# Two attention stages written without hardware loops, and a new order of products in the 1024-token stage

### Which function is being tuned?

```python
def mha(x, qkv_w, proj_w, proj_b, rel_table, rel_idx):      # 4 heads of 32
    q, k, v = (x @ qkv_w.T) ...
    attn = einsum("bhnd,bhmd->bhnm", q, k) * hd ** 0.5
    attn = softmax(attn + bias[None], axis=-1)
    out = einsum("bhnm,bhmd->bhnd", attn, v)
    return out @ proj_w.T + proj_b

def tblock(x, ...):
    net = layernorm(mha(x, ...) + x, ln_g, ln_b)
    return (net @ fc1_w.T + fc1_b) @ fc2_w.T + fc2_b + net

net = tblock(window_partition(groupnorm(x), 7, 7), ...)      # block stage
net = tblock(window_partition(net, 32, 32), ...)             # 1024-token stage
return x + net
```

### Which lines change?

Three things change. The hardware loops of the block stage and of the 1024-token stage are written out, so all strips and windows are straight code. In the 1024-token stage the value product runs over two key tiles in every second step instead of one in each. The other products stand behind the transposes of their step instead of ahead of them, and almost all move to odd steps; ScalarE then reads their bank at the end of the step, and VectorE one step later (for "r" at the end of the same step). The copy of the finished attention output (att_raw) is one step earlier in the first half and behind the step's copy of the transposes.

```diff
--- before.py
+++ after.py
@@ -95,12 +95,13 @@
 KINDS = ("w", "var", "y", "k", "q", "r", "pj", "cz", "v", "o", "t")
 
 
-GRID_TURNS = [("var", 0, -1, 0), ("y", 0, -1, 0), ("w", 0, 1, 0), ("w", 1, 1, 0), ("k", 0, 1, 0),
-              ("k", 1, 1, 0), ("r", 1, -1, 0), ("pj", 1, -1, 0), ("cz", 1, -1, 0), ("q", 0, 1, 0),
-              ("var", 1, -1, 0), ("y", 1, -1, 0), ("q", 1, 1, 0), ("v", 0, 1, 0), ("v", 1, 1, 0),
+GRID_TURNS = [("var", 0, -1, 0), ("w", 0, 1, 0), ("y", 0, -1, 0), ("w", 1, 1, 0), ("k", 0, 1, 0),
+              ("k", 1, 1, 0), ("v", 0, 1, 0), ("r", 1, -1, 0), ("pj", 1, -1, 0), ("cz", 1, -1, 0),
+              ("var", 1, -1, 0), ("y", 1, -1, 0), ("q", 0, 1, 0), ("q", 1, 1, 0), ("v", 1, 1, 0),
               ("r", 0, 0, 0), ("pj", 0, 0, 0), ("cz", 0, 0, 0)]
 
-TURN_STEPS = [1, 2, 3, 4, 6, 9, 10, 12, 14, 17, 18, 19, 20, 21, 24, 26, 27, 31]
+TURN_STEPS = [1, 2, 3, 5, 7, 9, 11, 12, 13, 15, 17, 19, 21, 23, 25, 26, 27, 29]
+KT_RUN = 2
 BLOCK_TURNS = [("v", 0, UPS, 0), ("o", 0, -3, 1), ("cz", 0, -4, 2), ("t", 0, -2, 0), ("t", 1, -2, 3),
                ("k", 0, UPS, 1), ("var", 0, -4, 2), ("pj", 0, -3, 0), ("q", 0, UPS, 3), ("y", 0, -4, 2)]
 GRID_PER = {kind: 2 for kind in KINDS}
@@ -470,13 +471,7 @@
 
     def over(eng, body):
 
-        for first in range(-1, 3):
-            body(first, first // 2, first % 2)
-        pairs = (NSTRIP - 5) // 2
-        with eng.Fori(0, pairs) as i:
-            body(i * 2 + 3, i + 1, 1)
-            body(i * 2 + 4, i + 2, 0)
-        for s in range(3 + 2 * pairs, NSTRIP + 1):
+        for s in range(-1, NSTRIP + 1):
             body(s, s // 2, s % 2)
 
     with nc.Block() as block:
@@ -845,16 +840,7 @@
 
     def over(eng, body):
 
-
-
-        body(-1, -1, 1)
-        body(0, 0, 0)
-        pairs = (NWIN - 3) // 2
-        if pairs > 0:
-            with eng.Fori(0, pairs) as i:
-                body(i * 2 + 1, i, 1)
-                body(i * 2 + 2, i + 1, 0)
-        for w in range(1 + 2 * pairs, NWIN + 1):
+        for w in range(-1, NWIN + 1):
             body(w, w // 2, w % 2)
 
     def turns_at(w, s):
@@ -874,7 +860,7 @@
         n %= UNITS
         return (v, n // GROUP, n % GROUP) if there(v, NWIN) else None
 
-    O_DONE = [LAG + UNITS // 2, LAG + UNITS - UNITS]
+    O_DONE = [LAG + UNITS // 2 - 1, LAG - 1]
 
     net1_tokens = bass.AP(net1.tensor, 0, [[HW * P, HW], [TPP * P, HW // TPP], [1, TPP * P]])
 
@@ -984,18 +970,19 @@
                                           kstack[p][:, h, k * 512:(k + 1) * 512], start=True, stop=True)
                         mm.then_inc(scored, 1)
                     v, u = (w, s - 2) if s >= 2 else (w - 1, s - 2 + UNITS)
-                    for n, kind, half, at in turns_at(w, s):
-                        product(w, p, n, kind, half, at)
                     if there(v, NWIN):
                         turn_half(v, u, 0, b)
                     if there(v, NWIN):
                         turn_half(v, u, 1, b)
-                    step = value_step(w, s)
+                    for n, kind, half, at in turns_at(w, s):
+                        product(w, p, n, kind, half, at)
+                    step = value_step(w, s) if (s - LAG) % KT_RUN == 0 else None
                     if step:
-                        v, g, kt = step
+
+                        v, g, first = step
                         pv = p if s >= LAG else 1 - p
                         col = (g % 2) * QG * P
-                        if kt == 0:
+                        if first == 0:
 
                             last = v * UNITS + (g + 1) * GROUP
                             for k in range(2):
@@ -1004,11 +991,12 @@
                                 t.wait_ge(taken["v"], count(v, 1))
                             if g % 2 == 0 and positive(v * 2 + g // 2):
                                 t.wait_ge(att_copied, v * 2 + g // 2)
-                        for h in range(NH):
-                            mm = t.matmul(o_ps[HD * h:HD * (h + 1), col:col + QG * P],
-                                          vals[pv][:, kt, HD * h:HD * (h + 1)], probs_t[g % 2][:, h, kt, :],
-                                          start=(kt == 0), stop=(kt == QT - 1))
-                        if kt == QT - 1:
+                        for kt in range(first, first + KT_RUN):
+                            for h in range(NH):
+                                mm = t.matmul(o_ps[HD * h:HD * (h + 1), col:col + QG * P],
+                                              vals[pv][:, kt, HD * h:HD * (h + 1)], probs_t[g % 2][:, h, kt, :],
+                                              start=(kt == 0), stop=(kt == QT - 1))
+                        if first + KT_RUN == QT:
                             mm.then_inc(group_done, 1)
 
             over(t, body)
@@ -1054,18 +1042,6 @@
             def body(w, wh, p):
                 for s in range(UNITS):
                     b = s % 2
-                    for half in range(2):
-                        if s == O_DONE[half]:
-                            v = w - half
-                            if there(v, NWIN):
-
-                                n = count(v, half)
-                                a.wait_ge(group_done, n * (GPW // 2))
-                                if positive(n - 1):
-                                    a.wait_ge(taken["r"], n - 1)
-                                a.activation(att_raw[:, :], o_ps[:, :], ACT.Copy).then_inc(att_copied, 1)
-                    for _, kind, half, at in turns_at(w, s):
-                        read_bank(kind, half, at, p)
                     v, u = (w, s - 2) if s >= 2 else (w - 1, s - 2 + UNITS)
                     if there(v, NWIN):
                         n = v * UNITS + u
@@ -1076,6 +1052,15 @@
                                 a.wait_ge(group_done, v * GPW + g - 1)
                         a.activation(probs_t[g % 2][:, h, 0:4, qi * P:(qi + 1) * P], t_ps[:, 0, :],
                                      ACT.Copy).then_inc(pt_copied[0], 1)
+                    for half in range(2):
+                        v = w - half
+                        if s == O_DONE[half] and there(v, NWIN):
+
+                            n = count(v, half)
+                            a.wait_ge(group_done, n * (GPW // 2))
+                            if positive(n - 1):
+                                a.wait_ge(taken["r"], n - 1)
+                            a.activation(att_raw[:, :], o_ps[:, :], ACT.Copy).then_inc(att_copied, 1)
                     if there(w, NWIN):
                         n = w * UNITS + s
                         a.wait_ge(biased, n + 1)
@@ -1085,6 +1070,8 @@
                             a.wait_ge(inverted, 2 * (w - 1))
                         a.activation(probs[:, b, :], score[:, b, :], ACT.Exp, bias=row_min[:, b:b + 1], scale=-1.0,
                                      accum_out=row_sum[:, p, s:s + 1]).then_inc(exp_done, 1)
+                    for _, kind, half, at in turns_at(w, s):
+                        read_bank(kind, half, at, p)
 
             over(a, body)
 
@@ -1144,6 +1129,13 @@
                             v_.wait_ge(group_done, v * GPW + g - 1)
                         v_.tensor_copy(probs_t[g % 2][:, h, 4:8, qi * P:(qi + 1) * P],
                                        t_ps[:, 1, :].rearrange("p (k q) -> p k q", k=4)).then_inc(pt_copied[1], 1)
+
+                    for _, kind, half, at in turns_at(w, s - 1) if s else turns_at(w - 1, UNITS - 1):
+                        if kind != "r":
+                            read_bank(kind, half, at, p)
+                    for _, kind, half, at in turns_at(w, s):
+                        if kind == "r":
+                            read_bank(kind, half, at, p)
                     for half in range(2):
 
                         if s == (UNITS // 2 + 2, 2)[half] and there(w - half, NWIN):
```

### What does the profiler show before the change?

One profiled execution on the slowest core, in us unless ns is written; L12 is line 12 of the kernel. 1 busy time (PEld: TensorE's weight loads), 2 busy tenths in 40 slices (PEclk: granted clock), 3 DMA queues, 4 the chain that ended last, 5 costly groups with the idle time before them and its releaser, 6 DMA issues. The chain is left out here.

```text
span 5420.4 us, 131044 instructions
## 1 busy us (share of the span) xinstructions
PE 4967.3 (92%) x46382; PEld 3115.6 (57%) x46382; DVE 4202.2 (78%) x6648; ACT 4050.1 (75%) x6972; POOL 1011.3 (19%) x575
## 2 busy tenths in 40 slices
PE   2899999997999999999999999999999999999963
PEld 1666666664655555655555555555565555565642
DVE  5777777775887887888888888888888888888843
ACT  0666666675887787888788887887787778888864
POOL 1455555550111111110110110110111011011100
PEclk6999999998999999999999999999999999999987
DMA  6555555551111111111111111111111111111148
GB/s 222 144 145 145 145 144 144 143 130 51 46 35 41 47 35 41 46 35 41 46 35 41 46 40 39 43 41 39 42 44 39 39 42 39 41 48 35 36 203 373
DMA packets 213799, 423.94 MB, mean 78 GB/s; under 512 B 58800, under 2 KB 126896, under 8 KB 210352
## 3 DMA queue, kind: packets, MB, share of 16 engines
q1 hardware_dynamic: 195632, 359.84, 24.0%
q10 hardware_dynamic: 16400, 28.38, 1.4%
q0 software_dynamic: 1008, 25.69, 1.1%
HBM read 131.14 MB, written 77.07 MB: 38 GB/s over the span
## 5 line engine op out<-in xcount | busy, mean ns | idle before, releaser
L1133 DVE CUSTOM_DVE_ANT_0 g_score<-g_s_ps,gbias 128x1024 f32<-128x1024 f32 x1568 | 1920.4, 1225 | 568.3 <-PE g_s_ps L983 468.1
L1086 ACT ACTIVATE g_probs<-g_score,row_min 128x1024 f32<-128x1024 f32 x1568 | 1799.2, 1147 | 262.7 <-DVE row_min L1133 254.0
L967 PEld LDWEIGHTS g_t_ps<-ident,g_probs 128*128 128x128 f32 x12544 | 1470.6, 142 | 521.3 <-issue 383.8
L967 PE MATMUL g_t_ps<-ident,g_probs 128*128 128x128 f32 x12544 | 1649.3, 275 | 1.7 <-ACT g_probs_t L1077 0.9
L1145 DVE COPY g_probs_t<-g_t_ps 128x512 f32<-128x512 f32 x1568 | 1075.5, 686 | 128.2 <-PE g_t_ps L967 128.1
L1077 ACT ACTIVATE g_probs_t<-g_t_ps 128x512 f32<-128x512 f32 x1568 | 931.9, 594 | 310.8 <-PE g_t_ps L967 298.1
L983 PE MATMUL g_s_ps<-g_kstack,g_qstack 128*128 128x512 f16 x3136 | 964.1, 388 | 106.7 <-issue 96.3
L1008 PE MATMUL g_o_ps<-g_probs_t,g_vals 128*32 128x256 f32 x12544 | 1009.8, 394 | 4.9
L983 PEld LDWEIGHTS g_s_ps<-g_kstack,g_qstack 128*128 128x128 f16 x3136 | 179.2, 97 | 705.5 <-issue 589.6
L1170 POOL TENSOR_SCALAR inv_wide<-g_row_inv 128x512 f32<-128x512 f32 x98 | 146.5, 1495 | 1883.3 <-DVE g_row_inv L1155 1883.3
L1008 PEld LDWEIGHTS g_o_ps<-g_probs_t,g_vals 128*32 128x32 f32 x12544 | 249.8, 108 | 274.5 <-issue 272.6
(11 more groups left out here) (139 smaller groups left out, 5699.7 us busy)
## 6 DMA issues: line engine op xcount, KB each, us to landing
stack<-parts SPq DMA_DIRECT2D x1024, 98.0 KB
chunk<-in_x SPq DMA_DIRECT2D x49, 512.0 KB, 8.3
strip<-in_x SPq DMA_DIRECT2D x32, 784.0 KB, 5.9
net<-done_strip SPq DMA_DIRECT2D x32, 784.0 KB, 3.8
tokens<-net SPq DMA_DIRECT2D x49, 512.0 KB, 4.0
g_kstack<-g_kh SPq DMA_DIRECT2D x392, 64.0 KB, 2.0
g_kstack<-g_kl SPq DMA_DIRECT2D x392, 64.0 KB, 2.0
g_qstack<-g_qh SPq DMA_DIRECT2D x392, 64.0 KB, 2.0
```

The costliest lines, as they stand in the source:

```text
L967: mm = t.transpose(t_ps[:, k, m * P:(m + 1) * P], probs[:, b, at:at + P], c["ident"][:, :])
L1086: a.activation(probs[:, b, :], score[:, b, :], ACT.Exp, bias=row_min[:, b:b + 1], scale=-1.0, accum_out=row_sum[:, p, s:s + 1]).then_inc(e ...
L1133: v_.tensor_tensor_reduce(score[:, b, :], s_ps[:, b, :], c["gbias"][:, h, at:at + GW, :].rearrange("p r c -> p (r c)"), 1.0, 3.0e38, ALU.a ...
```

### What were the times without the change?

| | |
|---|---|
| median of 3 runs | 5424.05 us (5421.19 to 5424.82) |
| the profiled execution | 5421.97 us, span 5420.4 us |
| PE busy | 4967.3 us, 92% |
| DVE busy | 4202.2 us, 78% |
| ACT busy | 4050.1 us, 75% |
| POOL busy | 1011.3 us, 19% |
| mean granted clock of TensorE | 0.957 |

### What did the forecast say?

The prediction took TensorE to bound both attention stages. From 5424 us it took 106 and 64 us for the loops and 65 us for the order, giving 5189 us, range 5125 to 5262.

### Did it help?

Run time went down by 5.4%.

The changed kernel takes 5128.6 us (median of 4 runs, 5124.03 to 5131.29), the kernel before beside it 5422.6 us: 294 us less, a ratio of 0.9459 with a 95% interval of 0.9443 to 0.9476.

A forecast was written before the change was run, and what follows sets the result against it.

The forecast's parts named there:

- The two terms for the loops: Writing out the hardware loops saves 106 us in the 1024-token stage and 64 us in the block stage.
- the term for the order: 1024-token stage: pairing value groups saves 102 us over 784 pairs, of which 65 us is taken.
- The kernel is bounded by TensorE, and a jump of the hardware loop is lost time.: Both attention stages: TensorE bounds them, is 92% busy over the kernel, and at a jump waits for nothing but issue.
- The size of a jump, 4.8 us in the 1024-token stage, 106 us.: 1024-token stage: gaps of 1.70 and 2.23 us plus slower transposes cost 4.8 us; 22 jumps give back 106 us.
- The block stage, 64 us from its two gaps.: Block stage: the same two gaps at 12 jumps, 32.5 and 31.3 us, give back 64 us together.
- Two value tiles in a row pay the un-hidden end once, 0.13 us a pair, 102 us.: 1024-token stage: two value groups in a row pay their end once, saving 0.13 us a pair, 102 us for 784.
- Of that only 65 us stay, since VectorE becomes the next limit, and ScalarE's late reads of the single product bank may hold a product up.: 1024-token stage: VectorE fills 1.92 of 1.98 us, so 65 us are kept; ScalarE may delay products in steps 2, 12, 26.
- The other side, slower through waits for the banks.: 1024-token stage: TensorE waits 0.40 us a pair for transpose or product bank, 314 us, ending at 5568 us; slower 0.04.
- the bank, named second: 1024-token stage: ScalarE's late reads of the single product bank may hold a product up in steps 2, 12 and 26.

### Why was the prediction right, and which of its terms were too small?

The main cause: what made the kernel faster is, for four fifths, that the loops' jumps are gone. With the loops alone written out it took 5188.6 us, 233 us less than the 5421.2 before. The new order on top brings 60 us, to 5128.6.

The forecast was 5189 us, 5125 to 5262, as the sum of three terms. The time came out 60 us below, inside the range and close to its lower end. The direction and both causes were right. The two terms for the loops were too small, 170 us together against 233; the term for the order was right in size, 65 against 60, but its two parts were not.

- **The kernel is bounded by TensorE, and a jump of the hardware loop is lost time.** Right. Written out, the stage has no wait of TensorE for issue at all. With the new order of products and loops of four windows instead of two (10 inner jumps, not 22) the waits for issue fell from 121 to 53 us and the kernel from 5397 to 5308 us.
- **The size of a jump, 4.8 us in the 1024-token stage, 106 us.** Mis-sized. It measured 6.6 to 6.7 us, 147 us. One jump was read, and it was the cheapest of the 22: the distance of the same product over a pair of windows lay between 83.13 and 85.31 us across a jump, mean 84.07, and that one had 83.13. Its gaps were 1.70 and 2.23 us, where all gaps together give 4.4 us a jump. And of the half clock behind the gaps only the first eight transposes were counted, 0.87 us. At that jump granted clocks of 0.50 over 2.2 us and 0.77 over 2.0 us make 1.6 us; at another, with a distance of 85.29 us, TensorE was busy for 5.99 us at 0.50, which makes 3.0 us; the mean of all is 2.1. Gaps of 4.4 and a clock loss of 2.1 are 6.5 of the 6.6 us.
- **The block stage, 64 us from its two gaps.** Mis-sized in the same way: the stage became 92 us shorter with only the loops changed, 28 us or 2.3 a jump more than the gaps. The clock behind the gaps had been left out altogether: from 300 to 1100 us its mean was 0.95 with the loops and 1.00 with them written out.
- **Two value tiles in a row pay the un-hidden end once, 0.13 us a pair, 102 us.** Right for the end: two tiles hold TensorE 1.00 us, one held it 0.57, so 0.14 a pair, 110 us over 784 pairs. But the start was put at nothing. Eight transposes hold TensorE 0.97 us with a value product behind them and 0.88 without, so a pair saves another 0.10, and the whole is 0.24 us a pair, 188 us. The trace agrees with the Trainium skill, "TensorEngine Tiling (Array Packing)", section Key Properties, which says that changing the tiling mode, and not just the tile, drains TensorE: the weight load of the full-width scores starts no earlier than their matmul, at 3012.28 and still at 3004.75 in the changed kernel, and both savings come once for each change to and from the value product left out.
- **Of that only 65 us stay, since VectorE becomes the next limit, and ScalarE's late reads of the single product bank may hold a product up.** Right in size, 60 us, but by luck: what is saved and what is lost were both too small. The pairs save 16 times 0.24, 3.8 us a window, but a window went only from 77.41 to 76.07 us, so 2.5 us a window go to waits, 123 us in all where the forecast had 37. The waits by name show 0.9 us a window (42.0 us over 46.7 windows); the starts of the matmuls show more. Four products wait for ScalarE's reads of their bank, in steps 2, 3, 12 and 26, and lose 1.7 us together; the transposes wait once for VectorE's copy, 0.5 us. So the bank, named second, was the larger limit. The pairing alone, with the products in their old places, gained nothing (5200.0 us against 5188.6 with the loops alone); the new places alone lost 94 us (5282.2). Only together do they gain 60. In the changed kernel a step with two value tiles and one with a product are nearly equally long for TensorE, 2.4 and 2.2 us; that this levelling is what lets the other engines follow fits all these times, but no run changed the levelling alone.
- **The other side, slower through waits for the banks.** It didn't come, but it is near. With the products put ahead of the transposes again, all else as changed, the kernel took 5611.2 us: TensorE stood before them for ScalarE's late read of the bank, up to 1.9 us, with the transposes behind it that the other two engines needed. So late reads of the bank are bearable only with the products behind the transposes.

That TensorE stands at a jump for a fetch of instructions is likely, and not shown to the end. The profile calls both gaps issue and names no releaser. But at each of the 22 jumps six packets on the DMA queues for instructions fall into the two gaps, three and three, and around one jump they are all that was moved in 4.4 us, where the 30.8 us before it had four. For which engine they were, and that TensorE waited for them, the trace doesn't say. It fits the Trainium skill, "Runtime: NRT & Kernel Launch", section Instruction fetch mechanics, which says that a taken branch to a target outside the pages at hand has to wait for its page to be fetched. The trace agrees in kind: two gaps with one scores matmul between them, at each of the 22 jumps of the 1024-token stage and nowhere else in it. The waits against registers are no large part of it: windows inside a loop body took 77.49 us, straight ones 77.41, and in the new order 76.48 and 76.07.

### What carries over to other kernels?

Where one engine is busy end to end, a hardware loop's jump is dead time on it: here 6.6 to 7.7 us each, so either write the loop out or make its body longer. Read such a cost from the distance of the same instruction over all iterations, not from one gap, since the clock behind the gap is part of it and jumps differ (5.6 to 7.8 us here). Price a saving or a wait on TensorE by starts as well, not by idle time alone: here the waits cost 2.5 us a window where 0.9 were named. Grouping the value product to spare TensorE changes of tiling paid here only together with new places for the other products: judge pairs of steps against each buffer's depth, and put what may wait behind what others wait for.

### What was not expected of the hardware?

- A jump has two gaps, not one: TensorE gets one matmul out between them (1.70 and 2.23 us, or 3.50 and 2.37 in the new order with loops).
- After those gaps of 3.9 us, broken by one matmul, the granted clock was 0.50, the 1.2 GHz level, over the next 2.2 us, and 0.77 in the mean over the 2.0 us after that; eight transposes took 1.91 us and not 1.04. After gaps of 2.21 and 2.51 us at another jump it was 0.50 while TensorE was busy for 5.99 us.
- A value product in four column tiles costs TensorE time on both sides: 0.10 us at its start and 0.14 at its end.
- The jump cost 7.5 us in the new order and 6.6 in the old; the gaps grew from 4.4 to 5.5 us. Its reason stays open.
